# A fused adapter kernel: other group sizes, five chunk sums, and new instruction orders on all engines

## What was changed

Eleven groups stay, and their number of pairs becomes 1,1,1,2,2,2,2,2,1,1,1 where it was 1,1,1,1,2,2,2,2,2,1,1. `SUMMED` has five groups (seven pairs) where it had six (eight pairs). `STORES` keeps the last four groups as single pairs in its list. The orders on POOL, ACT, DVE and PE are written for the new groups. What each step does is unchanged.

```diff
--- before.py
+++ after.py
@@ -14,16 +14,16 @@
 NT = S // K2
 DC = D // P
 HALF = P // 2
-SIZES = (1, 1, 1, 1, 2, 2, 2, 2, 2, 1, 1)
+SIZES = (1, 1, 1, 2, 2, 2, 2, 2, 1, 1, 1)
 NG = len(SIZES)
 FIRST = [sum(SIZES[:g]) for g in range(NG + 1)]
 MAXP = max(SIZES)
 NP = FIRST[NG]
 LAST = NP - 1
 WARM = 6
-STORES = tuple((FIRST[g], SIZES[g]) for g in range(NG - 3)) + tuple((n, 1) for n in range(FIRST[NG - 3], LAST - 1))
+STORES = tuple((FIRST[g], SIZES[g]) for g in range(NG - 4)) + tuple((n, 1) for n in range(FIRST[NG - 4], LAST - 1))
 UB_SLOTS = 8
-SUMMED = (0, 1, 2, 3, 4, 5)
+SUMMED = (0, 1, 2, 3, 4)
 BY_POOL = tuple(range(LAST))
 SUM_FIRST = tuple(range(NP))
 LATE = LAST - 1
@@ -194,26 +194,25 @@
             add_chunks(2)
             add_chunks(3)
             add_down(2)
-            add_ub(0)
             add_chunks(4)
             add_down(3)
-            add_chunks(5)
+            add_ub(0)
+            add_ub(1)
             add_down(4)
-            add_ub(1)
             add_ub(2)
+            add_ub(3)
             add_down(5)
-            add_ub(3)
             add_ub(4)
+            add_ub(5)
             add_down(6)
-            add_ub(5)
             add_ub(6)
+            add_ub(7)
             add_down(7)
-            add_ub(7)
             add_ub(8)
+            add_ub(9)
             add_down(8)
-            add_ub(9)
+            add_down(9)
             add_ub(10)
-            add_down(9)
             add_down(10)
             add_ub(11)
             add_ub(12)
@@ -278,47 +277,47 @@
             relu(1)
             move_sum(0)
             move_xT(3)
+            move_sum(1)
             scale_ub(0)
             move_xT(4)
-            move_sum(1)
             relu(2)
             scale_ub(1)
+            move_sum(2)
+            scale_ub(2)
+            relu(3)
             move_xT(5)
-            move_sum(2)
-            relu(3)
-            scale_ub(2)
             move_sum(3)
             scale_ub(3)
+            move_sum(4)
+            move_xT(6)
             relu(4)
-            move_xT(6)
-            move_sum(4)
             scale_ub(4)
             move_sum(5)
+            move_sum(6)
+            scale_ub(5)
+            relu(5)
             move_xT(7)
-            relu(5)
-            scale_ub(5)
-            move_sum(6)
+            scale_ub(6)
             move_sum(7)
-            scale_ub(6)
+            move_sum(8)
+            scale_ub(7)
             relu(6)
             move_xT(8)
-            scale_ub(7)
-            move_sum(8)
+            scale_ub(8)
             move_sum(9)
-            scale_ub(8)
+            move_xT(9)
+            move_sum(10)
             relu(7)
             scale_ub(9)
-            move_xT(9)
-            move_sum(10)
+            move_xT(10)
             move_sum(11)
-            move_xT(10)
             scale_ub(10)
-            relu(8)
             scale_ub(11)
             move_sum(12)
-            move_sum(13)
+            relu(8)
             relu(9)
             scale_ub(12)
+            move_sum(13)
             move_sum(14)
             relu(10)
             scale_ub(13)
@@ -404,45 +403,45 @@
             move_ub()
             multiply_ug(0)
             scale_down(2)
+            multiply_ug(1)
             add_x(0)
-            multiply_ug(1)
             scale_down(3)
+            multiply_ug(2)
             add_x(1)
-            multiply_ug(2)
+            add_x(2)
             scale_down(4)
-            add_x(2)
             multiply_ug(3)
             add_x(3)
-            scale_down(5)
             multiply_ug(4)
             add_x(4)
+            scale_down(5)
             multiply_ug(5)
+            multiply_ug(6)
             add_x(5)
+            add_x(6)
             scale_down(6)
-            multiply_ug(6)
             multiply_ug(7)
-            add_x(6)
+            multiply_ug(8)
             add_x(7)
+            add_x(8)
             scale_down(7)
-            multiply_ug(8)
             multiply_ug(9)
-            add_x(8)
             add_x(9)
+            multiply_ug(10)
             scale_down(8)
-            multiply_ug(10)
+            add_x(10)
             multiply_ug(11)
-            add_x(10)
             scale_down(9)
             add_x(11)
+            multiply_ug(12)
             scale_down(10)
-            multiply_ug(12)
+            add_x(12)
             multiply_ug(13)
-            add_x(12)
             multiply_ug(14)
             add_x(13)
             add_ub_to_tile(LATE)
+            multiply_ug(15)
             add_x(14)
-            multiply_ug(15)
             add_rest(15)
 
         @block.tensor
@@ -560,48 +559,48 @@
             ug_rows()
             row_sums(0)
             down_product(1)
+            transpose_x(2)
             row_sums(1)
-            transpose_x(2)
             ub_rows()
             up(0)
             transpose_x(3)
+            up(1)
             down_product(2)
             row_sums(2)
             transpose_x(4)
-            up(1)
             down_product(3)
             row_sums(3)
+            up(2)
             transpose_x(5)
-            up(2)
             down_product(4)
             row_sums(4)
             up(3)
+            up(4)
             transpose_x(6)
             down_product(5)
             row_sums(5)
-            up(4)
             up(5)
+            up(6)
             transpose_x(7)
             down_product(6)
             row_sums(6)
-            up(6)
             up(7)
+            up(8)
             transpose_x(8)
             down_product(7)
             row_sums(7)
-            up(8)
             up(9)
+            transpose_x(9)
+            up(10)
             down_product(8)
             row_sums(8)
-            transpose_x(9)
-            up(10)
+            transpose_x(10)
             up(11)
-            transpose_x(10)
             down_product(9)
             row_sums(9)
+            up(12)
             down_product(10)
             row_sums(10)
-            up(12)
             up(13)
             up(14)
             up(15)
```

## What the kernel has to compute

```python
dg = cond @ down_gamma          # (64, 64)
db = cond @ down_beta           # (64, 64)
ug = cond @ up_gamma            # (64, 256)
ub = cond @ up_beta             # (64, 256)
w_down = down_project[None] * dg[:, None, :] + db[:, None, :]
act = relu(einsum('bsd,bdh->bsh', x, w_down))
w_up = up_project[None] * ug[:, None, :] + ub[:, None, :]
out = x + (einsum('bsh,bhd->bsd', act, w_up) + x)
```

## The kernel as it stood

| What | Value |
|---|---|
| median of 3 runs | 44.95 us (42.99, 44.95, 45.08) |
| the profiled execution's own time | 43.39 us |
| its span | 41.5 us |
| PE busy | 35.1 us (85%) |
| DVE busy | 28.1 us (68%) |
| ACT busy | 27.7 us (67%) |
| POOL busy | 30.3 us (73%) |
| granted TensorE clock | 1.00 |

### Its profile

How to read it: one execution, slowest core, us unless ns; L and a number is a source line. 1 busy time by engine, 2 the same in 40 slices (tenths; PEclk the granted TensorE clock), 3 DMA queues, 4 the chain that set the end, 5 groups by cost and what they waited for, 6 DMA issues and landing times. The chain is left out here.

```text
span 41.5 us, 1112 instructions
## 1 busy us (share of the span) xinstructions
PE 35.1 (85%) x377; PEld 24.4 (59%) x377; DVE 28.1 (68%) x51; ACT 27.7 (67%) x72; POOL 30.3 (73%) x38
## 2 busy tenths in 40 slices
PE   0999968999999999999999999999999955993000
PEld 0997646675777665748755865566698421680000
DVE  2000330654691969988889997799999899999300
ACT  0195414137889969997997599798699779970000
POOL 3200060748299999999999999898999999999000
PEclk9999999999999999999999999999999999999999
DMA  0196999999999998100660700920840570396891
GB/s 0 43 278 148 280 312 328 333 391 339 403 399 395 410 399 304 63 24 18 235 253 14 255 0 8 410 95 0 332 182 0 237 284 0 150 377 239 306 391 61
DMA packets 4406, 9.02 MB, mean 217 GB/s; under 512 B 1008, under 2 KB 1456, under 8 KB 4400
## 3 DMA queue, kind: packets, MB, share of 16 engines
q1 hardware_dynamic: 3872, 8.49, 54.9%
q10 hardware_dynamic: 528, 0.46, 3.6%
HBM read 4.75 MB, written 4.19 MB: 215 GB/s over the span
## 5 line engine op out<-in xcount | busy, mean ns | idle before, releaser
L171 POOL TENSOR_TENSOR out_sb<-out_sb,ub_part 128x512 f32<-128x512 f32 x14 | 17.7, 1280 | 0.3
L263 ACT ACTIVATE ub_part<-ub,act_sum 128x256 f32<-128x256 f32 x29 | 13.1, 497 | 0.1
L373 DVE TENSOR_TENSOR up_ps<-up_ps,ug 128x512 f32<-128x512 f32 x14 | 9.5, 697 | 2.3 <-ACT act_sum L253 2.1
L237 ACT ACTIVATE xT<-xT_ps 128x512 f32<-128x512 f32 (+1 forms) x11 | 8.6, 784 | 3.0 <-PE xT_ps L487 2.8
L187 POOL TENSOR_TENSOR chunk_sum<-xT 128x256 f32<-128x256 f32 (+1 forms) x6 | 5.5, 914 | 6.2 <-ACT xT L237 6.1
L504 PE MATMUL down_ps<-xT,dp_sb 128*64 128x128 f32 (+1 forms) x88 | 9.3, 331 | 0.5 <-DMA dp_sb<-in_L_cond_down_project 0.5
L383 DVE SCALAR_TENSOR_TENSOR out_sb<-x_sb,up_ps 128x512 f32<-128x512 f32 x14 | 9.4, 681 | 0.3
L541 PE MATMUL up_ps<-up_sb,act 64*128 64x257 f32 x56 | 8.9, 414 | 0.0
L164 POOL TENSOR_TENSOR down_sum<-scaled 128x128 f32<-128x128 f32 (+1 forms) x11 | 6.4, 584 | 0.8 <-DVE scaled L352 0.6
L487 PEld LDWEIGHTS xT_ps<-ident,x_sb 64*128 64x128 f32 x128 | 5.6, 143 | 1.8 <-issue 1.1
L504 PEld LDWEIGHTS down_ps<-xT,dp_sb 128*64 128x64 f32 x88 | 5.0, 136 | 2.6 <-DVE scaled L352 0.7
(11 more groups left out here) (41 smaller groups left out, 18.7 us busy)
## 6 DMA issues: line engine op xcount, KB each, us to landing
x_sb<-in_x SPq DMA_DIRECT2D x5, 512.0 KB, 7.3
out<-out_sb SPq DMA_DIRECT2D x4, 512.0 KB, 2.8
out<-out_sb SPq DMA_DIRECT2D x7, 256.0 KB, 2.0
x_sb<-in_x SPq DMA_DIRECT2D x6, 256.0 KB, 4.5
out<-out_sb ACTq DMA_DIRECT2D x1, 256.0 KB, 2.3
up_sb<-in_L_cond_up_project ACTq DMA_DIRECT2D x2, 64.0 KB, 3.7
up_cond<-in_L_cond_up_gamma SPq DMA_DIRECT2D x1, 128.0 KB, 4.2
up_cond<-in_L_cond_up_beta SPq DMA_DIRECT2D x1, 128.0 KB, 4.0
```

The lines of the kernel that those rows point to most:

```text
L171: nc.gpsimd.tensor_tensor(out_sb[:, tiles, :], out_sb[:, tiles, :], ub_part[:, BY_POOL.index(n) % UB_SLOTS], ALU.add).then_inc(out_ready, 1)
L237: nc.scalar.activation(xT[:, g % 2, 0:2 * cols].rearrange("d (m r p) -> d r m p", r=2, p=HALF), xT_ps[:, :, 0:cols].rearrange("d r (m p) - ...
L263: nc.scalar.activation(ub_part[:, i % UB_SLOTS, j, :], ub[:, :], ACT.Copy, scale=act_sum[:, n, j:j + 1]).then_inc(ub_part_ready, 1)
L373: nc.vector.tensor_tensor(scaled_to, block_ps, ug[:, :].unsqueeze(1).to_broadcast([P, 2, D]), ALU.mult).then_inc(ug_part_ready, 1)
```

## A guess before measuring

From about 12 us no single engine was taken to bound the kernel, POOL and DVE both being nearly full. A 0.15 us gain against some tenths of waiting cancelled within about 0.3 us, giving 44.8 us (43.0 to 45.7).

## Timing with the edit

New time over old: 1.0175, so slower.

The changed kernel takes 44.31 us in the median of six runs (43.56 to 45.55), the kernel before 43.52 us in six runs beside it (42.99 to 45.08). The ratio of the comparable runs is 1.0175, with a 95% interval from 1.0129 to 1.0222: it is slower by about 0.0175 x 43.52 = 0.76 us. The scatter within each kernel is larger than that: the ratio leaves out runs over 1.5% above the fastest of their kernel, among them executions whose first products run at half speed, which costs over a microsecond.

What follows compares the result with a forecast made beforehand.

Steps and rivals of the forecast that it cites:

- DVE and POOL are both full from 12 us on: Main flow: no single engine bounds; both run nearly without a gap, so time is won only where DVE's idle time shrinks.
- POOL has only 0.43 us to lose: Kernel's end: POOL finishes at 38.33 us, DVE at 38.76 us; losing over 0.43 us makes POOL end last.
- The 0.73 us that the dropped chunk sum saves POOL: Fourth group, now double: its chunk sum starts about 0.30 + 0.42 = 0.72 us later, spending POOL's saved 0.73 us.
- the wait before pair 1's product: Early DVE: pair 1's sum no longer stands behind a 1.02 us move, so most of the 0.85 us wait goes.
- they cancel within 0.3 us: Early DVE: 0.85 - 0.7 gives 0.15 us of gain, against some tenths on the second wait.
- the scaling of the third group: Early DVE: scaling of group 2 stands behind pair 1's up product and the longer transposes, about 0.7 us later.
- At the end three single groups give nothing: Tail: three single groups feed the last pairs in smaller steps, but both engines are full; given nothing.
- PE gets a few tenths more for the row sums: PE: two more row-sum terms replace POOL's dropped chunk sum, costing a few tenths of a us.

## Review

### Why the prediction was wrong

The prediction was 44.8 us, a hair under the 44.95 us that the kernel before had at first, with gain and loss cancelling. The measured ratio is 1.0175 (1.0129 to 1.0222), slower by about 0.76 us. That the measured 44.31 us lies in the stated range of 43.0 to 45.7 us is luck: the range was laid around a median of 44.95 us, and in six runs the kernel before had a median of 43.52.

**The main cause.** GpSimd (POOL) got less work and more waiting, and became the engine that ends last. Its busy time fell by 0.79 us (30.32 to 29.53) and its end moved from 38.33 to 39.49 us, so it stood idle 1.16 + 0.79 = 1.95 us longer. Four waits make this up, and smaller gaps elsewhere give 0.4 us back (0 stands for less than 0.15 us):

| POOL waits for | before, us | changed, us | more |
|---|---|---|---|
| DVE's scaled sums of the second group | 0.33 | 0.74 | 0.41 |
| the transposed x of the fourth group | 0.76 | 1.71 | 0.95 |
| the transposed x of the fifth group | 0 | 0.24 | 0.24 |
| ub_part and scaled sums in the tail | 0 | 0.77 | 0.77 |

VectorE (DVE) ended at 39.05 us, only 0.29 us later than the 38.76 us of before, so the end passed from DVE to POOL and moved from 38.76 to 39.49 us, by 0.73 us. Two runs bear on that. With the fourth group's transposes waiting for the data of one pair instead of two, and reading that pair's rows twice, POOL ended at 38.99 us, still 0.43 us behind DVE, and the kernel was 0.79% slower than before. With most of one late add taken from POOL as well, POOL waited 0.42 and 0.32 us for DVE, and the ratio was 1.0032 (0.9989 to 1.0076). The intervals of the two ratios overlap, so it is the waits that bear this out and not the ratios alone.

How much came early and how much in the tail can be estimated from POOL's rows. The add of the two halves of DVE's scaled sums, for the last double group, started at 29.80 us before and at 28.57 us in the changed kernel, which from there on has one add of `ub_part` and one add of single halves more to do, 1.64 us. Before, 8.53 us were left from there to POOL's end. Without new waits the changed kernel would have ended at 28.57 + 8.53 + 1.64 = 38.74 us, 0.41 us later than before; it ended at 39.49, and the tail made the other 0.75 us. Where the fourth group waited for one pair's data, the same sum from its start at 28.07 us gives 38.24 us, no later than before, and the tail added its 0.75 us all the same (38.99). So in these traces the larger part is the tail, and the early part goes away with the late data.

Point by point:

- *DVE and POOL are both full from 12 us on; POOL has only 0.43 us to lose.* Right, and the key to the result: POOL lost 1.16 us, took the end over, and the last work ended 0.73 us later. The span grew by 1.1 us (41.5 to 42.6), as from the issue of the last store to the end it also took about 0.3 us longer in that execution.
- *The 0.73 us that the dropped chunk sum saves POOL is spent at once on the longer transposes and the longer move of the double fourth group (0.72 us).* The mechanism was right, but the term was mis-sized: that chunk sum started 1.19 us later. The two lengths were as foretold, 0.30 and 0.42 us; the other 0.47 us is that the transposes started at 10.69 us instead of 10.22. The part left out was the data. With the transposes waiting for one pair's 256 KB they started at 10.24 us, with the full 512 KB at 10.69, 11.23 and 10.57 us in three traces. Taking the wait away shortened POOL's wait from 1.71 to 1.20 us.
- *For DVE, the wait before pair 1's product goes and others come; they cancel within 0.3 us.* The sum came out, as DVE's end moved by 0.29 us, but not by its terms, and that is luck. The 0.85 us wait did go, and DVE's waits for the activations' sum fell from 2.1 to 1.0 us in all. In exchange the scaling of the third group came 1.26 us later and not 0.7 (12.74 instead of 11.48 us), and DVE's waits for the down products and row sums rose from 0.6 to 2.8 us.
- *At the end three single groups give nothing, since both engines are full.* This is the step that failed most plainly: a term put at nothing that measured about 0.75 us. POOL waited there 0.15 us for ub_part and 0.62 us for DVE's scaled sums, where the kernel before has no wait over 0.14 us. The last group's halves were done at 35.12 us instead of 33.90, and the 4.4 us of adds behind them, as long as before, could not make that up. With nothing but a single-group tail in the kernel before (and its own order of it), the kernel was 2.3% slower (1.0176 to 1.0284).
- *PE gets a few tenths more for the row sums.* True (PE's busy time rose from 35.10 to 35.62 us), and not what cost the time. With one chunk sum given back to POOL and the terms gone from PE, the kernel was slower still, ratio 1.0371 (1.0288 to 1.0455).
- Not seen at all: in the new order PE transposes the third group before the row sums of the second, and the halves of the second group then start at 9.70 us instead of 9.28. That is the 0.41 us of the table's first line.

What stays open is the exact split of the 0.76 us. The traces give about 0.5 us to late data, but they are of a longer execution of the changed kernel (44.49 us) than its median. In the kernel before with the same 512 KB transfer alone, the late data moved the end by 0.7 us in one trace, while the compared runs showed no loss (0.9951, 0.9914 to 0.9989), so that part seems to come and go between executions. The cost of the whole change differed between series too: a later one of three compared runs gave 1.0316 (1.0214 to 1.0417). The order of the row sums was not tried by itself, nor was a tail that is the change's own on the head of before.

On transfers, the Trainium skill, "SBUF — State Buffer", section "The DMA setup-cost knee", advises for DMA-bound transfers to "coalesce into the largest single transfer you can". Here two pairs in one transfer save a transfer, but nothing can start on the first until the second has landed: the wait of 0.27 to 1.17 us on PE is what that looked like. The rule is one for the transfer rate, and between 5 and 10 us the rate was no higher with the merged transfer (313 GB/s) than before (338 GB/s); this kernel's first groups hang on the time at which each lands.

### What to carry to other kernels

When two engines are both full, count for each the slack to the end and every new wait, and not only the work that is moved: here 0.79 us less work came with 1.95 us more idle time. Making an early group larger delays everything behind it by its longer steps and by the landing of its whole transfer; keep the first groups small until the engines are full. At the end, look at how much work the engine that ends last has left after the last group's inputs reach it (4.4 us here), since nothing was left there to make up for inputs that came late. Exchanging two steps on POOL in the tail only moved the wait: its end came 0.23 us later.

### What the runs showed of the hardware

TensorE has executions in which it runs its products between about 5 and 10 us at half speed. The down product of a group of one pair takes 1.12 and 1.07 us instead of 0.66 and 0.61, and its steps follow one another at 0.21 us instead of 0.11, as at the lower of its two levels, 1.2 and 2.4 GHz, while the granted clock in the records is 1.00 throughout. What the engine did before is the same in both, to 0.01 us: six warm-up products from 1.05 us and the first transposes at 3.92 us, both at the slower pace (the transposes took 0.79 us in the kernel before and in the half-speed trace alike, and 0.47 us for the next group of before). The ways part at the product that starts at 4.66 us, which took 0.45 us before and 0.69 in the half-speed trace; why is not shown. The Trainium skill, "TensorE: Matmul & The Clock Gate", section "Seeing it yourself", says that on trn2 the trace's clock events have been observed to be unreliable. The trace agrees, as the clock row says 1.00 where the product takes 1.12 us. The length of a known product is the better witness.

The landing of one 512 KB transfer in the same place of the queue varied between executions, too: with the same order of loads the transposes that wait for it started at 10.57 us, 10.69 us and 11.23 us, the second on another chip than the other two.
